# Attention and expert layer: three single PSUM banks in a ring for the maximum units and three for the scores, with one exponential per head

## The diff under test

The eight banks are dealt out anew. The scores get one tensor of three banks and so do the maximum units; unit number n uses bank n modulo 3 of its ring. Each score matmul waits and signals for itself, and ScalarE runs one exponential of 512 columns for each head where it ran one of 1,024 columns for each pair of heads. The two pairs of semaphores become one pair. In a key step the order on TensorE was: maximum, scores 0 and 1, maximum, scores 2 and 3, maximum, weighting, maximum. It becomes: maximum, score 0, maximum, score 1, maximum, score 2, maximum, weighting, score 3. The wait for all kept projections moves ahead of the first maximum unit, since the third bank of that ring also serves the projections. Projections and expert steps keep their buffering, on other banks.

```diff
--- before.py
+++ after.py
@@ -36,6 +36,7 @@
 FIRST_CHUNKS, AHEAD_FIRST = 8, 8
 CHUNKS = [(2 * (c // 4) + (c % 2), 1 - c % 4 // 2) for c in range(16)]
 MAX_BLOCKS = GH * (HALF // P) * 2
+RING = 3
 REGION = T + P
 STEPS = T * TOPK // P + E - 1
 EARLY = (TILES - 5) * TOPK - E + 1
@@ -171,7 +172,7 @@
         y_s = sb("y_s", [P, Y_SLOTS, HID])
         y_t = sb("y_t", [P, 2, HID])
         dest_s = sb("dest_s", [P, Y_SLOTS, 2], U32)
-        warm = sb("warm", [P, 2])
+        warm = sb("warm", [P, RING])
         sum_mv = sb("sum_mv", [P, OUTS, 4, 2])
         sum_scale = sb("sum_scale", [P, OUTS, 4, 3])
         pad_i = sb("pad_i", [1, E], I32)
@@ -189,22 +190,24 @@
 
         y_in = spare.rearrange("p (n k t o) -> p n k t o", n=OUTS, k=TOPK, o=HID)
 
-        score = [ps(f"score{n}", [P, 2, HALF]) for n in range(2)]
-        block_ps = [ps(f"block_ps{n}", [P, HALF]) for n in range(2)]
+        score_ps = ps("score_ps", [P, RING, HALF])
+        block_ps = ps("block_ps", [P, RING, HALF])
         acc = ps("acc", [P, HALF])
         misc = ps("misc", [P, 512])
 
         names = """ld_w0 ld_w1 ld_w2 ld_w3 ld_x ld_xT0 ld_xT1 ld_xT2 ld_xT3 ld_xT4 ld_xT5 ld_xT6 ld_xT7 ld_scale ld_const ld_ffn consts_pool consts_dve consts_k
             proj_done vproj_done v_kept qk_kept top_parts dve_parts pool_parts stored0 stored1 rows_ready0 rows_ready1 rows_ready2 rows_ready3 v_ready0 v_ready1 max_ready max_done maxT_ready max_steps max_rows
-            score_ready0 score_ready1 exp_done0 exp_done1 pv_done ctx_ready
+            score_ready exp_done pv_done ctx_ready
             tile_ready xb_steps ctxT_done norm_steps normT_done normT_out oproj_done ln_steps pool_ln
             x1_done x1T_done x1T_out logits_done route_steps ranks_done place_steps choose_steps exp_steps numbered
             row_sent0 row_sent1 row_sent2 row_sent3 step_in0 step_in1 step_in2 step_in3 step_in4 step_in5
             x1_kept pad_steps pad_sent dump_sent table_steps table_ready xsT_done xsT_out h_done gate_done hid_steps y_done
             y_steps w1_ready y_sent0 y_sent1 y_sent2 y_loaded0 y_loaded1 y_loaded2 y_loaded3 y_loaded4 y_loaded5 y_loaded6 y_loaded7 add_steps rstd_done shift_done fin_done out_done pool_steps""".split()
         s = {n: sem(n) for n in names}
-        score_ready = [s["score_ready0"], s["score_ready1"]]
-        exp_done = [s["exp_done0"], s["exp_done1"]]
+        first_banks = [score_ps[:, 0, :], score_ps[:, 1, :], score_ps[:, 2, :], block_ps[:, 2, :]]
+        v_banks = [misc[:, :], block_ps[:, 0, :], block_ps[:, 1, :]]
+        ffn_up = [[score_ps[:, 0, :], score_ps[:, 1, :]], [score_ps[:, 2, :], block_ps[:, 0, :]]]
+        ffn_in, ffn_out = block_ps[:, 1, 0:P], [acc[:, 0:HID], block_ps[:, 2, 0:HID]]
 
         rows_ready = [s[f"rows_ready{k}"] for k in range(ROW_SLOTS)]
         v_ready = [s[f"v_ready{k}"] for k in range(2)]
@@ -329,7 +332,7 @@
                     if rows:
                         if m == 0:
                             all_stored(FIRST_CHUNKS + 2 * uu + 2)
-                        sp.wait_ge(score_ready[1], (4 * m + uu + 1) * KT)
+                        sp.wait_ge(s["score_ready"], (4 * m + uu + 1) * KT * GH)
                         load_rows(m + 1, uu)
                     if (m, uu) == (0, 2):
                         sp.dma_start(x_all[:, :, :], x.rearrange("(t p) h -> p t h", p=P)).then_inc(s["ld_x"], 16)
@@ -353,7 +356,7 @@
                 sp.wait_ge(row_sent[rr], (LAST // 4 - rr // 3) * TOPK * 16)
             sp.wait_ge(s["dump_sent"], 16)
             sp.wait_ge(s["ld_ffn"], FFN_LOADS * 16)
-            sp.wait_ge(score_ready[1], (4 * MACROS - 2) * KT)
+            sp.wait_ge(s["score_ready"], (4 * MACROS - 2) * KT * GH)
             sp.wait_ge(s["tile_ready"], LAST)
             sp.wait_ge(s["table_ready"], 1)
 
@@ -399,7 +402,7 @@
                 r, n = i // 2, i % 2
                 h, q = r // 4, r * P
                 pe.wait_ge(s["max_done"], u * MAX_BLOCKS + i + 1)
-                nc.tensor.matmul(block_ps[n][:, :], q_rows[slot][0:ROWS, q:q + P],
+                nc.tensor.matmul(block_ps[:, (u * MAX_BLOCKS + i) % RING, :], q_rows[slot][0:ROWS, q:q + P],
                                  k_rows[slot][0:ROWS, h, n * HALF:(n + 1) * HALF],
                                  start=True, stop=True).then_inc(s["max_ready"], 1)
 
@@ -409,20 +412,17 @@
                 nc.tensor.matmul(misc[0:PARTS * 16, 0:P], max_cut[:, :, :].rearrange("p i r -> p (i r)"), ident_b[:, :],
                                  start=True, stop=True).then_inc(s["maxT_ready"], 1)
 
-            def scores(u, kt, pr, slot):
-                pe.wait_ge(exp_done[pr], u * KT + kt + 1)
-                for hh in range(2):
-                    h = 2 * pr + hh
-                    ins = nc.tensor.matmul(score[pr][:, hh, :], k_rows[slot][:, h, kt * P:(kt + 1) * P],
-                                           q_rows[slot][:, h * HALF:(h + 1) * HALF], start=True, stop=True)
-                ins.then_inc(score_ready[pr], 1)
+            def scores(u, kt, h, slot):
+                n = (u * KT + kt) * GH + h
+                pe.wait_ge(s["exp_done"], n + 1)
+                nc.tensor.matmul(score_ps[:, n % RING, :], k_rows[slot][:, h, kt * P:(kt + 1) * P],
+                                 q_rows[slot][:, h * HALF:(h + 1) * HALF], start=True, stop=True).then_inc(s["score_ready"], 1)
 
             def weigh(u, kt, slot):
 
                 if kt == 0:
                     pe.wait_ge(s["ctx_ready"], u + 1)
-                for pr in range(2):
-                    pe.wait_ge(exp_done[pr], u * KT + kt + 2)
+                pe.wait_ge(s["exp_done"], (u * KT + kt + 1) * GH + RING)
                 for h in range(GH):
                     ins = nc.tensor.matmul(acc[32 * h:32 * h + VW, :], v_grp[slot][:, kt, h, :],
                                            probs[:, kt % 2, h, :], start=(kt == 0), stop=(kt == KT - 1),
@@ -467,12 +467,12 @@
                 pe.wait_ge(s[f"ld_xT{it}"], 16)
                 if c >= 4:
                     pe.wait_ge(s["qk_kept"], c - 3)
-                nc.tensor.matmul(score[c % 4 // 2][:, c % 2, :], w_in[:, n, :], xT_all[:, it * HALF:(it + 1) * HALF],
+                nc.tensor.matmul(first_banks[c % 4], w_in[:, n, :], xT_all[:, it * HALF:(it + 1) * HALF],
                                  start=True, stop=True).then_inc(s["proj_done"], 1)
 
             def project_v(it):
 
-                bank = (misc, block_ps[0], block_ps[1])[it % 3]
+                bank = v_banks[it % 3]
                 if it == 0:
                     pe.wait_ge(s["ld_w2"], 16)
                 if it >= 3:
@@ -493,13 +493,13 @@
             pe.wait_ge(s["consts_pool"], 1)
             pe.wait_ge(s["consts_dve"], 2)
             pe.wait_ge(rows_ready[0], ROWS_DMAS * 16)
+            pe.wait_ge(s["qk_kept"], len(CHUNKS))
             for i in range(MAX_BLOCKS):
                 max_block(0, 0, i)
             max_T(0)
             pe.wait_ge(rows_ready[1], ROWS_DMAS * 16)
             for i in range(AHEAD_FIRST):
                 max_block(1, 1, i)
-            pe.wait_ge(s["qk_kept"], len(CHUNKS))
 
             def macro(m, epi, first, last, opening=False):
                 for uu in range(4):
@@ -526,13 +526,16 @@
                         if kt == 1 and epi and not (first and uu == 0):
                             epi_ranks(e - 1, (uu - 1) % 4, misc, e)
                         max_blocks(plan[kt][2:3])
+                        scores(u, kt, 2, slot)
                         if kt == 1:
                             pe.wait_ge(v_ready[uu % 2], groups_copied(m, uu))
+                        max_blocks(plan[kt][3:4])
                         if kt > 0:
                             weigh(u, kt - 1, uu % 2)
                         elif not (opening and uu == 0):
                             weigh(u - 1, KT - 1, (uu - 1) % 2)
-                        max_blocks(plan[kt][3:])
+                        max_blocks(plan[kt][4:])
+                        scores(u, kt, 3, slot)
                         if kt == 2 and epi:
                             pe.wait_ge(s["place_steps"], e * PLACE_STEPS + FREE)
                         if kt == 5 and has_next:
@@ -546,8 +549,7 @@
                             stage(e, uu, misc, *([e + 1] if stage is epi_back else []))
 
             macro_loops(pe, macro)
-            xp = block_ps[0][:, 0:P]
-            yp = [acc, block_ps[1]]
+            xp, yp = ffn_in, ffn_out
 
             def rows_T(j, k):
                 pe.wait_ge(step_in[k], (j // SLOTS + 1) * 2 * 16)
@@ -560,7 +562,7 @@
                 for n in range(2):
                     for c in range(FC):
                         w = w1_s[:, k % 2, c * P:(c + 1) * P] if n == 0 else wb_s[k][:, c * P:(c + 1) * P]
-                        ins = nc.tensor.matmul(score[k % 2][:, n, c * P:(c + 1) * P], w, xT_s[:, k % 2, :],
+                        ins = nc.tensor.matmul(ffn_up[k % 2][n][:, c * P:(c + 1) * P], w, xT_s[:, k % 2, :],
```

(36 more changed lines are left out.)

## The computation

```python
q = split_heads(tlin(x, w_q, s_q, b_q)); k = ...; v = ...      # 4 x 16 x 1024 x 8
scores = einsum('bhqd,bhkd->bhqk', q, k) / sqrt(8)
attn = softmax(scores, axis=-1)
ctx = einsum('bhqk,bhkd->bhqd', attn, v)
x = layernorm(x + tlin(ctx, w_o, s_o, b_o))
logits = x @ Wr + br;  pr, idx = top_k(logits, 2);  w = softmax(pr)
y = sum over the 2 chosen experts e of w_e * ((silu(x @ W1[e] + b1[e]) * (x @ W2[e] + b2[e])) @ W3[e] + b3[e])
out = layernorm(x + y)
```

## The kernel as it stood

| | |
|---|---|
| measured, median of 3 | 1123.98 us (1118.74 to 1128.1) |
| profiled execution, its own time | 1125.07 us |
| its span | 1123.4 us |
| busy TensorE, VectorE, ScalarE, GpSimd | 1056.5, 903.5, 681.7, 378.0 us |
| L755 maxima, 1,024 of 128x512 | mean 682 ns |
| L675 exponentials, 512 of 128x1024 | mean 1022 ns |
| L402 maximum units, 1,024 in two groups | mean 410 and 385 ns |
| L416 scores, 1,024 in two groups | mean 389 and 379 ns |
| L427 weighting, 2,048 | mean 602 ns |
| context copies L650 from 300 to 900 us | 24, so 25.0 us per unit |

### Its profile

How to read it: one execution, slowest core, us unless ns; L and a number is a source line. 1 busy time by engine, 2 the same in 40 slices (tenths; PEclk the granted TensorE clock), 3 DMA queues, 4 the chain that set the end, 5 groups by cost and what they waited for, 6 DMA issues and landing times.

```text
span 1123.4 us, 20424 instructions
## 1 busy us (share of the span) xinstructions
PE 1056.5 (94%) x6383; PEld 454.1 (40%) x6383; DVE 903.5 (80%) x2465; ACT 681.7 (61%) x1018; POOL 378.0 (34%) x781
## 2 busy tenths in 40 slices
PE   8799999999999999999999999999999999999980
PEld 4112222222223222222223222222222799999980
DVE  4867888888888888888888888888885677776656
ACT  5025666666666666666666666666668755555544
POOL 7412231222323222222333222222233455553333
PEclk9659999999999999999999999999999999999995
DMA  6511251114213311112211111112103444454426
GB/s 188 161 28 52 70 136 33 38 39 129 50 40 92 83 38 38 38 38 54 52 39 40 40 38 38 38 39 42 33 6 87 160 155 158 158 174 163 165 98 224
DMA packets 56932, 92.37 MB, mean 82 GB/s; under 512 B 12422, under 2 KB 33542, under 8 KB 54518
## 3 DMA queue, kind: packets, MB, share of 16 engines
q1 hardware_dynamic: 50524, 80.68, 25.9%
q0 software_dynamic: 4720, 9.99, 2.7%
q10 hardware_dynamic: 1584, 0.41, 0.2%
HBM read 48.68 MB, written 18.37 MB: 60 GB/s over the span
## 4 chain that ended last, share of the span: by engine, by line
PE 82%; DVE 10%; issue 2%; SPq 2%; DMA 2%; ACT 1%; POOL 1%; ACTq 0%; DVEq 0%; POOLq 0%
PE block_ps L402 25%; PE acc L427 22%; PE score L416 17%; PE score L563 9%; DVE block_max L755 7%; PE acc L573 2%; PE block_ps L573 2%; PE misc L435 1%; SPq L373 1%; DMA bias_q<-in_b_q 1%; PE misc L444 1%; DVE stats L1072 1%; PE score L470 1%; SPq L375 1%; PE block_ps L555 1%
## 5 line engine op out<-in xcount | busy, mean ns | idle before, releaser
L755 DVE TENSOR_REDUCE block_max<-block_ps 128x1 f32<-128x512 f32 x1024 | 664.9, 682 | 110.0 <-PE block_ps L402 105.4
L675 ACT ACTIVATE probs<-score 128x1024 f32<-128x1024 f32 x512 | 500.1, 1022 | 271.4 <-PE score L416 271.3
L427 PE MATMUL acc<-probs,v_grp 128*9 128x512 f32 x2048 | 271.1, 602 | 0.0
L402 PE MATMUL block_ps<-k_mem,q_mem 72*128 72x512 bf16 x512 | 201.6, 410 | 13.3 <-DVE block_max L755 6.2
L402 PE MATMUL block_ps<-spare,q_mem 72*128 72x512 bf16 x512 | 188.9, 385 | 8.1 <-DVE block_max L755 2.2
L416 PE MATMUL score<-q_mem,k_mem 75*128 75x512 bf16 x512 | 157.3, 389 | 0.0
L416 PE MATMUL score<-q_mem,spare 75*128 75x512 bf16 x512 | 151.5, 379 | 0.3 <-ACT probs L675 0.2
L402 PEld LDWEIGHTS block_ps<-k_mem,q_mem 72*128 72x128 bf16 x512 | 48.0, 100 | 221.4 <-DVE block_max L755 205.5
L402 PEld LDWEIGHTS block_ps<-spare,q_mem 72*128 72x128 bf16 x512 | 47.1, 98 | 208.5 <-DVE block_max L755 203.5
L563 PE MATMUL score<-xT_s,k_mem 128*128 128x128 f32 x952 | 119.7, 277 | 2.9 <-issue 2.8
L563 PEld LDWEIGHTS score<-xT_s,k_mem 128*128 128x128 f32 x952 | 111.9, 192 | 5.5 <-issue 4.6
(11 more groups left out here) (168 smaller groups left out, 996.4 us busy)
## 6 DMA issues: line engine op xcount, KB each, us to landing
k_mem<-wb SPq DMA_DIRECT2D x48, 324.0 KB
q_mem<-q_dram SPq DMA_DIRECT2D x32, 288.0 KB
k_mem<-k_dram SPq DMA_DIRECT2D x48, 192.0 KB
spare<-k_dram SPq DMA_DIRECT2D x48, 192.0 KB
x_s<-x_disp SPq DMA_DIRECT2D x71, 65.0 KB
spare<-y_disp SPq DMA_DIRECT2D x8, 512.0 KB, 6.7
q_mem<-wb SPq DMA_DIRECT2D x12, 324.0 KB
x_all<-wb SPq DMA_DIRECT2D x11, 324.0 KB
```

What stands on the lines that cost most here:

```text
L402: nc.tensor.matmul(block_ps[n][:, :], q_rows[slot][0:ROWS, q:q + P], k_rows[slot][0:ROWS, h, n * HALF:(n + 1) * HALF], start=True, stop=Tr ...
L427: ins = nc.tensor.matmul(acc[32 * h:32 * h + VW, :], v_grp[slot][:, kt, h, :], probs[:, kt % 2, h, :], start=(kt == 0), stop=(kt == KT - 1 ...
L675: nc.scalar.activation(probs[:, kt % 2, 2 * pr:2 * pr + 2, :], score[pr][:, :, :], ACT.Exp, scale=SCALE).then_inc(exp_done[pr], 1)
L755: nc.vector.tensor_reduce(block_max[:, odd, i % 2, i // 2:i // 2 + 1], block_ps[i % 2][:, :], AX.X, ALU.max).then_inc(s["max_done"], 1)
```

## On the chip

New time over old: 0.957, so faster.

The changed kernel takes 1074.91 us (median of 4, 1074.18 to 1076.17), the kernel before 1123.7 us (median of 4). The ratio is 0.957 with a 95% interval of 0.953 to 0.961, so the change saves 49 us, twice what was predicted.

The account below looks back on a forecast made before the run. The prediction took TensorE's 23.5 us per unit as the new floor, VectorE's 22.4 us close beneath. From 1124 us it took 29 us for the units and added 5 us for the tail: 1100 us, range 1084 to 1122.

Parts of the forecast that it names:

- The term for the steady units: Attention units: three banks end TensorE's 0.17 us waits at two maximum units per key step; 1.0 us off about 29 units, 29 us.
- The new limit: Steady units: floor becomes TensorE's 23.5 us per unit, VectorE's 22.4 us close beneath; 24.0 us taken for uneven epilogue work.
- The step that failed: Stretch before the first context copy: the forecast gave it no term in 1124 - 29 + 5 = 1100 us.
- The sum: Whole kernel: 1124 us, minus 29 us for the units, plus 5 us for the tail, gives 1100 us.
- The term for the tail: Last 12 key steps, without maximum units: ScalarE sets the pace, plus 0.3 to 0.5 us each, about 5 us.
- the straight line: ScalarE exponentials: from 0.96 us (1,024 columns) and 0.37 us (128), 512 take 0.55 to 0.62 us; key step 2.2 to 2.5.
- The rival named for the other side: Key steps: score 3 and fourth maximum unit hold TensorE, 0.1 us in each of 256, 1150 us; slower by over 1%: 0.12.

## Looking back

### Why the prediction was right in direction and wrong in size

**The main cause.** Two things together make the kernel faster: a third bank for the maximum units, and a new order of the key step, with scores and maximum units alternating and the fourth maximum unit ahead of the weighting. Over the whole kernel neither pays alone. Each unit of attention ends with one copy of its context; by the distance of these copies, a unit with epilogue takes, in microseconds:

| order of the key step | maximum ring two deep | three deep |
|---|---|---|
| old, paired scores in 2 x 2 banks (the kernel before) | 25.36 | not possible in eight banks |
| old, single scores in three banks | 25.96 | 25.58 |
| new, paired scores in 2 x 2 banks | 28.54 | not possible in eight banks |
| new, single scores in three banks | 28.54 | 24.23 (the changed kernel) |

In the new order the third bank is worth 28.54 - 24.23 = 4.31 us per unit, in the old one 0.38 us. The changed kernel with its ring held to two took 1206.7 us, the changed banks in the old order 1117.9 us, the new order on the banks of before 1211.8 us; with both it took 1074.9 us, where the kernel before has 1120 to 1124 us.

**How it works.** VectorE needs about 0.65 us for one maximum and has four per key step; TensorE computes one in 0.22 us, but then is away for the weighting (0.98 us) and a score. In the changed kernel three banks are filled ahead of the weighting, so VectorE has work while TensorE is away, and TensorE finds a free bank when it returns. With two banks, that order makes TensorE wait for VectorE ahead of the weighting: the chain of a unit passes through two reductions (0.69 + 0.61 us) in six of its eight key steps and through one in the other two. The old order puts the fourth maximum unit behind the weighting, and its chain has only two reductions of 0.70 us in a unit.

In the old order, too, the third bank takes these reductions out of the chain. But it is only to be had with single score banks, and these do not suit the old order. Two scores in a row twice make the fourth need the bank of the first of the same key step, whose exponential is still running: 0.21 us in each of the eight key steps, 1.7 us per unit. In the new order the maximum units between the scores give the exponentials this time. What is left in the changed kernel is one wait of TensorE per unit for the routing on GpSimd (0.6 us at the weight load, less in the matmuls), which the old order does not show. It may be why the two orders differ by 25.58 - 24.23 = 1.35 us and not by 1.7 us; no run tests this. With the ring held to two, single scores in the old order take 25.96 us, 0.60 us more than the pairs of the kernel before.

No run separates the two parts of the new order. Since the old order with three banks shows no wait for VectorE, alternating the scores may be enough, and that the fourth maximum unit must stand ahead of the weighting is not shown.

**The term for the steady units named the right waits and was a little small.** The prediction took 1.0 us off each of 29 units, 29 us, since with three banks TensorE would no longer wait 0.17 us for each of two maximum units per key step. It started from 25.0 us, a count of copies in a window; the unit took 25.36 us and now takes 24.23 us. 25 units with epilogue lose 1.13 us each, 28.3 us, and the four ahead of them 7.6 us (the three without epilogue work 2.1 us each), in all 35.9 us. The waits for VectorE did leave the chain. But the prediction credited this to the banks alone; in the old order they gave almost nothing over the whole kernel. The new limit was named rightly: TensorE is busy 273.66 us of 275, with VectorE below it at 251.69 us.

**The step that failed: the start was left out of the sum.** The prediction began with the steady units and gave the stretch before the first context copy nothing. It holds 16.7 us of the 50.2 us that the span shrank. The first key step begins at 55.8 us instead of 60.5 us, mostly because the 40 maximum units ahead of it follow VectorE's pace without a pause (a matmul every 0.60 us, where two banks gave 0.70 us): 4.7 us. The other 12.0 us lie in unit 0, where the granted clock is half until 89.0 us before and until 65.6 us after. A key step of unit 0 (five maximum units) in the kernel before takes 6.32 us at the half clock and 3.77 us at the full one. Unit 0 ran 28.5 us at half before and 9.8 us after; as an estimate, 18.7 x (1 - 3.77 / 6.32) = 7.5 us are the clock's. The other 4.5 us go with the shorter key step, 3.07 us at full clock. Of the 16.7 us, 7.3 us hang on the third bank: with the ring held to two in this stretch only, the first key step began at 59.9 us, a key step at full clock took 3.67 us, and the first copy came at 95.0 us and not at 87.8 us. Here, unlike in the steady units, each part also gained alone: the first copy came at 90.9 us with the changed banks in the old order, and at 97.0 us with the new order on the banks of before. The profile before showed this stage plainly (half clock and 26.20 us of TensorE work from 60 to 88 us), so it could have been given a term; when the clock would return in the changed kernel could not be read from it.

**Where the 50.2 us lie.** The sum had 24 us. The missing 26.2 us are the 16.7 us of the start, 6.9 us by which the 29 units lost more than 29 us, and 2.6 us by which the tail cost less than 5 us.

**What brings the clock back is not settled.** With the new order and a ring two deep at the start it was back at 68.6 us (changed banks) and 69.5 us (banks of before), in the changed kernel at 65.6 us; with the old order it came at 71 us (single scores, three deep), 82 us (two deep) and 89.0 us (the kernel before). Filling the largest repeated gap of TensorE in unit 0 of the kernel before gave 82 us and no shorter time in the median. Each of these is one profiled execution. Part of the differences can lie between executions of one kernel: 13 of the kernel before ran from 1116.4 to 1130.8 us, the fastest with a mean granted clock of 0.971 and the slowest with 0.955, so the share of the clock in the gain of the median is uncertain. The Trainium skill, TensorE: Matmul & The Clock Gate, Part 1, says that "activity releases the throttle" and that the moment varies between runs. The traces agree that the clock came back while TensorE was at work, but dense work did not set the moment: with the changed banks in the old order TensorE was busy without a gap from 52 us on, and the clock stayed at half until 71 us.

**The term for the tail was too large.** The prediction charged the finer exponentials 0.3 to 0.5 us in each of the last 12 key steps, 5 us. The last two units, which hold these key steps, cost 0.0 and 1.2 us. Behind the last copy the span took 1.2 us more, where no exponentials of scores are left; four other kernels with the changed banks took 244.1 to 245.5 us there, where this one took 247.2 us, so this is no price of the change. The price of one exponential was wrong: the straight line gave 0.55 to 0.62 us for 512 columns, but in a row each adds only (1.58 - 0.605) / 2 = 0.49 us, and (3.80 - 0.605) / 6 = 0.53 us in the longer row of the last units, which may hold short waits. One of 1,024 adds (3.84 - 1.022) / 3 = 0.94 us, so splitting it costs 0.04 to 0.12 us. The mean duration of a single activation (605 and 1022 ns) holds a part that overlaps with the next. The Trainium skill, Perfetto Trace Analysis, section Optimizing Scalar/DVE Operations, gives ScalarE an overhead of about 51 ns per instruction on PSUM and says that profiled latency is about twice that, as half of it overlaps with the next instruction. The 0.04 us of the shorter row are near these 51 ns; the overlap in these rows, 0.605 - 0.49 = 0.12 us and 1.022 - 0.94 = 0.08 us, is larger.

**The rival named for the other side** was that the fourth maximum unit, now ahead of the weighting, and the score behind it would hold TensorE, at 1150 us. The stall at the fourth maximum unit is real. It appears as soon as the ring is two deep, and then costs more than was said: 1206.7 us. The third bank is what keeps it away. The score behind the weighting takes 0.32 us instead of 0.22 us, but so does the maximum unit that stands there in the old order.

### What to carry to other kernels

Buffer depth and issue order belong together. An order that fills three banks ahead of the longest foreign work gained 4.31 us per unit from the third bank, and with two banks it ruined the kernel. In the old order the third bank brought 0.38 us per unit, because the banks that made room for it brought a wait of their own. Count how long the producer is away, ask whether the full banks feed the consumer for that long, and look in the chain for the wait that takes the place of the one removed. Price each stage with its own rows, the start with its low clock too, and price a split instruction by the distance between starts in a row, not by the mean duration of one.

### What the runs showed of the hardware

- Exponentials of 512 columns from PSUM start every 0.49 us in a row, those of 1,024 every 0.94 us, though single ones last 0.605 and 1.022 us. Splitting was nearly free.
- The granted clock stayed at half for over 50 us in the kernel before (0.50 from 36 to 88 us, full from 89.0 us), although TensorE was busy 26.2 of the 28 us from 60 to 88 us. With the changed banks in the old order it stayed at half from 52 to 71 us while TensorE was busy without a gap. The moment of its return lay 23 us apart between profiles of kernels that do the same work in another order.
